# An attention and slot-expert layer on eight cores: the third group's W2 placed ahead of the fourth group's W1 and Wg, the slots read by a running softmax in two parts, and the weight ring begun in slots 0 to 2

**Profiler page.** One profiled execution on the slowest core, in us unless ns is written; L12 is line 12 of the kernel. 1 busy time (PEld: TensorE's weight loads), 2 busy tenths in 40 slices (PEclk: granted clock), 3 DMA queues, 4 the chain that ended last, 5 costly groups with the idle time before them and its releaser, 6 DMA issues.

```text
span 212.1 us, 3495 instructions; the slowest of 8 cores (207.3 to 212.1 us)
## 1 busy us (share of the span) xinstructions
PE 185.3 (87%) x1317; PEld 125.6 (59%) x1317; DVE 100.1 (47%) x268; ACT 68.2 (32%) x162; POOL 57.5 (27%) x86
## 2 busy tenths in 40 slices
PE   2959999999999999897799999999679696769982
PEld 2648698888898868675664242623551264445961
DVE  5359512777748999784814251022450230000663
ACT  2167460343242445685410402035313000000241
POOL 1208380039933667785001000000000000000043
PEclk9999988999999999999999999999979999999999
DMA  5999999999649579999999599999999999992002
GB/s 100 288 306 321 328 338 326 340 343 332 243 151 227 230 189 303 312 331 306 297 237 332 187 244 297 324 340 334 348 345 340 334 334 359 230 337 100 0 0 99
DMA packets 11797, 56.90 MB, mean 268 GB/s; under 512 B 1266, under 2 KB 3076, under 8 KB 6532
## 3 DMA queue, kind: packets, MB, share of 16 engines
q1 hardware_dynamic: 11780, 56.68, 83.9%
HBM read 56.15 MB, written 0.52 MB: 267 GB/s over the span
## 4 chain that ended last, share of the span: by engine, by line
PE 63%; DMA 13%; DVE 9%; POOL 5%; issue 4%; ACT 4%; SPq 0%; POOLq 0%; DVEq 0%
PE bank L1229 13%; DMA half<-in_experts 12%; PE bank L1478 12%; PE bank L1265 5%; PE bank L1514 4%; PE bank L1315 3%; PE bank L1274 3%; POOL small L480 2%; PE bank L1491 2%; PE bank L1403 2%; PE bank L1397 2%; PE bank L1338 2%; PE bank L1619 1%; PE bank L1286 1%; DMA cst<-in_cst 1%
## 5 line engine op out<-in xcount | busy, mean ns | idle before, releaser
L1478 PE MATMUL bank<-slot,small 128*1 128x512 f32 x232 | 26.3, 597 | 1.6 <-DMA slot<-in_experts 1.6
L1229 PE MATMUL bank<-wx 128*128 128x512 f32 (+1 forms) x108 | 25.1, 377 | 2.4 <-DVE wx L856 1.6
L557 POOL TENSOR_TENSOR slots<-small,cst 128x128 f32<-128x128 f32 x2 | 0.8, 409 | 87.8 <-ACT small L802 87.8
L1229 PEld LDWEIGHTS bank<-wx 128*128 128x128 f32 x108 | 18.3, 188 | 6.5 <-issue 2.7
L480 POOL TENSOR_TENSOR small<-small 128x2 f32<-128x2 f32 (+1 forms) x19 | 13.3, 700 | 16.0 <-DVE small L838 7.8
L1478 PEld LDWEIGHTS bank<-slot,small 128*1 128x1 f32 x232 | 5.3, 83 | 19.8 <-issue 15.9
L1397 PE MATMUL bank<-cst 128*128 128x128 f32 x115 | 16.1, 279 | 0.5 <-DVE small L1122 0.5
L1315 PE MATMUL bank<-wo,q 128*128 128x256 f32 x64 | 16.2, 384 | 0.1
L515 POOL TENSOR_TENSOR q<-q,st 128x256 f32<-128x256 f32 (+1 forms) x12 | 11.8, 993 | 15.9 <-DVE st L894 15.7
L1397 PEld LDWEIGHTS bank<-cst 128*128 128x128 f32 x115 | 12.7, 143 | 4.8 <-issue 4.7
L1101 DVE COPY slots<-bank 128x512 f32<-128x512 f32 x4 | 2.8, 692 | 25.8 <-PE bank L1478 25.8
(11 more groups left out here) (256 smaller groups left out, 334.4 us busy)
## 6 DMA issues: line engine op xcount, KB each, us to landing
slot<-in_experts SPq DMA_DIRECT2D x41, 1024.0 KB, 20.4
half<-in_experts SPq DMA_DIRECT2D x12, 512.0 KB, 19.4
slots<-in_wqkv SPq DMA_DIRECT2D x3, 512.0 KB, 8.3
x<-in_x SPq DMA_DIRECT2D x4, 256.0 KB, 8.3
slot<-in_experts SPq DMA_DIRECT2D x2, 512.0 KB, 21.9
wo<-in_wo SPq DMA_DIRECT2D x1, 512.0 KB, 10.7
result<-slots SPq DMA_DIRECT2D x4, 128.0 KB, 1.7
dwq<-in_d_wq SPq DMA_DIRECT2D x1, 256.0 KB, 8.9
```

The source lines that it names most:

```text
L1229: ins = nc.tensor.matmul(dst, wt[:, k, cols], r[:, k], start=n == 0, stop=n == 3 * KC - 1)
L1478: ins = nc.tensor.matmul(bank[2 * w + n][32 * j:32 * j + 1], hcur[:, part, e:e + 1], mats[j // 2][:, j % 2], start=part == 0, stop=part == ...
```

**Starting point.**

| | us |
|---|---|
| median of 3 runs | 214.45 (214.07 to 218.37) |
| the profiled execution's own time | 213.87 |
| its span on the slowest core (core 6) | 212.1 |
| spans of the 8 cores | 207.3 to 212.1 |
| TensorE busy in the span | 185.3 (87%) |
| VectorE, ScalarE, GpSimd busy | 100.1, 68.2, 57.5 |
| moved by DMA | 56.90 MB, mean 268 GB/s |

**Computes.**

```python
x = x + layernorm(gated_attention(layernorm(x)))     # a scan over 1024 rows, 8 heads; not touched by the change
x = x + layernorm(slot_ffn(layernorm(x)))

def slot_ffn(x):                                     # x: (4, 1024, 256); 16 slots, 16 experts, F = 1024
    o = slot_query + mha(slot_query, x, x, d_W...)   # 16 slots read all rows, 16 heads of 16
    h = layernorm(o)                                 # slot e goes to expert e
    u = silu(einsum('besd,edf->besf', h, e_W1) + e_b1)
    g = silu(einsum('besd,edf->besf', h, e_Wg) + e_bg)
    o = o + einsum('besf,efd->besd', u * g, e_W2) + e_b2
    return mha(x, o, o, c_W...)                      # each row reads the 16 slots: softmax over 16, 16 heads
```

**Change tried.** W2 of group 2 moves ahead of W1 and Wg of group 3, in the order of the weight pieces and on TensorE. After it 12 of the 16 slots are complete: their keys, values and scores, the row maxima, the exponentials and the sums are made there, ahead of group 3. After group 3 the same is done for the last 4 slots (`late`), and a running softmax joins the two parts: a common maximum, a factor for the early part, one sum and one reciprocal. Values are spread over heads on VectorE and no longer on ScalarE and GpSimd. The ring takes in slot 0 and leaves out slot 4, which now holds the rows, so that its pieces begin in slots 0, 1, 2; the piece kept aside early goes to slot 3, part of which is filled by copies that wait for the fourth piece's use, not the second's. Small products are written with repeated columns (`repeated`), and the dummy transposes are placed anew. In the diff "..." marks what is left out.

```diff
...
+READ_PARTS = ((0, NS - GROUP), (NS - GROUP, NS))
+READ_COLUMNS = (8 * (NS - GROUP), P)
...
-Y_BANK = (5, 0, 7, 3)
-T_BANK = (6, 1, 2, 6)
+Y_BANK = (0, 1, 7, 3)
+T_BANK = (4, 6, 5, 4)
 SLOT_BANK = (4, 0, 1, 2)
 PARK_BANK = (3, 5, 6, 7)
+HEAD_COPIES = 512 // (2 * CH * BJ)
 PIECE = 2048
 SMALL = 924
-MATRICES = [(0, 0), (0, 1), (1, 0), (1, 1), (0, 2), (2, 0), (2, 1), (1, 2), (3, 0), (3, 1), (2, 2), (3, 2)]
+MATRICES = [(0, 0), (0, 1), (1, 0), (1, 1), (0, 2), (2, 0), (2, 1), (1, 2), (2, 2), (3, 0), (3, 1), (3, 2)]
...
-RING = [n for n in range(1, SLOTS) if not FIRST_Q <= n < FIRST_Q + Q_SLOTS]
-READ_SLOTS = 2
-SLOT_OF = list(range(SLOTS)) + RING + RING[1:]
+ROWS_SLOT = 4
+RING = [n for n in range(SLOTS) if n != ROWS_SLOT and not FIRST_Q <= n < FIRST_Q + Q_SLOTS]
+READ_SLOTS = (ROWS_SLOT - 1, ROWS_SLOT)
+SLOT_OF = list(range(SLOTS)) + RING + RING
 SLOT_OF = SLOT_OF[:PIECES]
 assert len(SLOT_OF) == PIECES
-assert max(n for n in range(PIECES) if SLOT_OF[n] < READ_SLOTS) < 4 * MATRICES.index((GROUPS - 1, 2))
+PARK_SLOT = READ_SLOTS[0]
+PARKED = SLOT_OF.index(PARK_SLOT, SLOTS)
+assert max(n for n in range(PIECES) if SLOT_OF[n] in READ_SLOTS) < 4 * MATRICES.index((GROUPS - 2, 2))
...
+        u_sb, g_sb = (slots_words[:, ROWS_SLOT * PIECE + i * F:ROWS_SLOT * PIECE + (i + 1) * F] for i in range(2))
...
+        def repeated(t, n):
+            return t.unsqueeze(1).to_broadcast([P, n, t.shape[1]])
...
+            g, w = MATRICES[PARKED // 4]
+            sp.dma_start(whole[FIRST_Q], a["experts"][(3 * g + w) * 4 + PARKED % 4]).then_inc(piece_in[FIRST_Q], 16)
...
+            for n in range(SLOTS, PIECES):
+                if n != PARKED:
+                    piece(n)
...
             for i in range(PAIRS):
-                second = prob[i][:, HQ:2 * HQ].rearrange("p (th s) -> p th s", s=NS)
+                weight = prob[i][:, HQ:2 * HQ].rearrange("p (h s) -> p h s", s=NS)
+                (_, split), (_, end) = READ_PARTS
                 pool.wait_ge(f_rec, i + 1)
-                nc.gpsimd.tensor_tensor(second, second, trec[:, i, 16:32].unsqueeze(2).to_broadcast([P, 16, NS]),
+                nc.gpsimd.tensor_tensor(weight[:, :, 0:split], weight[:, :, 0:split],
+                                        early_rate[:, i, MH:2 * MH].unsqueeze(2).to_broadcast([P, MH, split]), ALU.mult)
+                nc.gpsimd.tensor_tensor(weight[:, :, split:end], late[:, i, 32 + MH * GROUP:].rearrange("p (h s) -> p h s", s=GROUP),
+                                        trec[:, i, MH:2 * MH].unsqueeze(2).to_broadcast([P, MH, GROUP]),
                                         ALU.mult).then_inc(f_norm_second, 1)
...
-            act.wait_ge(piece_used, 2)
+            act.wait_ge(piece_used, PARK_SLOT + 1)
             for i in range(2):
-                ins = nc.scalar.copy(whole[1][:, i * 512:(i + 1) * 512], bank[PARK_BANK[i]])
-            ins.then_inc(piece_in[1], 8)
+                ins = nc.scalar.copy(whole[PARK_SLOT][:, i * 512:(i + 1) * 512], bank[PARK_BANK[i]])
+            ins.then_inc(piece_in[PARK_SLOT], 8)
             def up_out(g):
-                act.wait_ge(piece_used, used(g, 0))
+                act.wait_ge(piece_used, max(used(g, 0), ROWS_SLOT + 1))
...
+            def early_exponent(i):
+                act.wait_ge(f_cen, i + 1)
+                weight = prob[i].rearrange("p (th s) -> p th s", s=NS)[:, :, 0:READ_PARTS[0][1]]
+                nc.scalar.activation(weight, weight, ACT.Exp, scale=SCALE_S).then_inc(f_exp, 1)
+            def late_exponent(i):
+                act.wait_ge(f_cen, PAIRS + i + 1)
+                nc.scalar.activation(late[:, i], late[:, i], ACT.Exp, scale=SCALE_S).then_inc(f_exp, 1)
+            down_out(2)
+            early_exponent(0)
+            early_exponent(1)
             up_out(3)
             silu_exp(3)
-            down_out(2)
             down_out(3)
...
-            f_exponent(1)
+            late_exponent(0)
             act.wait_ge(vp_done, 1)
-            nc.scalar.copy(vp.rearrange("p m n -> p (m n)"), bank[4]).then_inc(vp_made, 1)
+            nc.scalar.copy(vp.rearrange("p m n -> p (m n)"), bank[2]).then_inc(vp_made, 1)
             f_transposed(0)
+            late_exponent(1)
...
                                         ALU.subtract).then_inc(wq_lo_made, 1)
             def softmax_centre(b):
-                heads = bank[HEAD_BANK][:, 0:BJ * HEADS].rearrange("p (j h) -> p j h", h=HEADS)
+                heads = bank[HEAD_BANK].rearrange("p (j c w h) -> p j c w h", j=BJ, c=CH, h=2)[:, :, :, 0]
                 dve.wait_ge(sum_done, CH * (b + 1))
-                link(nc.vector.tensor_reduce(smx[:, b], heads, X, ALU.max))
-                nc.vector.tensor_tensor(att[:, b], heads, smx[:, b].unsqueeze(2).to_broadcast([P, BJ, HEADS]), ALU.subtract) \
...
-                    link(nc.vector.tensor_scalar(qht[:, m], bank[VT_BANKS[1]][:, m * NS:(m + 1) * NS], dbq_c[:, m:m + 1], None, ALU.add))
+                    link(nc.vector.tensor_scalar(qht[:, m], bank[VT_BANKS[1]][:, m * P:m * P + NS], dbq_c[:, m:m + 1], None, ALU.add))
                     ins = nc.vector.tensor_tensor(qbd[:, m].rearrange("p (h s) -> p h s", s=NS),
                                                   qht[:, m].unsqueeze(1).to_broadcast([P, 8, NS]),
                                                   mask8.unsqueeze(2).to_broadcast([P, 8, NS]), ALU.mult)
@@ -1089,10 +1102,10 @@
             nc.vector.tensor_tensor(shift_own, *shifts_of_half, ALU.add).then_inc(own_made, 1)
-            dve.wait_ge(piece_used, 2)
+            dve.wait_ge(piece_used, PARK_SLOT + 1)
             for i in range(2, 4):
-                ins = nc.vector.tensor_copy(whole[1][:, i * 512:(i + 1) * 512], bank[PARK_BANK[i]])
-            ins.then_inc(piece_in[1], 8)
+                ins = nc.vector.tensor_copy(whole[PARK_SLOT][:, i * 512:(i + 1) * 512], bank[PARK_BANK[i]])
+            ins.then_inc(piece_in[PARK_SLOT], 8)
             def gate_out(g):
                 dve.wait_ge(piece_used, used(g, 1))
@@ -1119,7 +1132,7 @@
                 dve.wait_ge(yt_done, g + 1)
                 mine = o2t[:, :, g * GROUP:(g + 1) * GROUP]
                 dve.wait_ge(slots_made, g + 1)
-                nc.vector.tensor_tensor(mine, mine, bank[1][:, 0:KC * GROUP].rearrange("p (k j) -> p k j", k=KC),
+                nc.vector.tensor_tensor(mine, mine, bank[1][:, 0:KC * P].rearrange("p (k n) -> p k n", k=KC)[:, :, 0:GROUP],
                                         ALU.add).then_inc(slots_made, 1)
             def own_low():
@@ -1148,40 +1161,81 @@
             silu(2)
             own_low()
             centre_output()
+            def spread(part, projected, bias, to, made):
+                count = READ_PARTS[part][1] - READ_PARTS[part][0]
+                for m in range(HM):
+                    nc.vector.scalar_tensor_tensor(out=to[m], in0=projected[:, m * READ_COLUMNS[part]:m * READ_COLUMNS[part] + 8 * count].rearrange("p (h s) -> p h s", h=8),
+                                                   scalar=bias[:, m:m + 1], in1=mask8.unsqueeze(2).to_broadcast([P, 8, count]),
+                                                   op0=ALU.add, op1=ALU.mult).then_inc(made, 1)
+            def spread_keys(part):
+                dve.wait_ge(kv_done, 2 * part + 1)
+                spread(part, bank[(4, 2)[part]], ckv_c[:, 0:HM],
+                       [kb[part][:, m].rearrange("p (h s) -> p h s", h=8) for m in range(HM)], kb_made)
+            def spread_values(part):
+                dve.wait_ge(kv_done, 2 * part + 2)
+                spread(part, bank[(7, 6)[part]], ckv_c[:, HM:2 * HM],
+                       [vb[:, m].rearrange("p (h s) -> p h s", h=8)[:, :, slice(*READ_PARTS[part])] for m in range(HM)], vb_made)
+            def early_weights(i):
+                return prob[i].rearrange("p (th s) -> p th s", s=NS)[:, :, 0:READ_PARTS[0][1]]
+            def early_centre(i):
+                count = READ_PARTS[0][1]
+                scores = bank[5 + i][:, 0:32 * count].rearrange("p (th s) -> p th s", s=count)
+                dve.wait_ge(f_s_done, i + 1)
+                link(nc.vector.tensor_reduce(tmx[:, i], scores, X, ALU.max))
+                nc.vector.tensor_tensor(early_weights(i), scores, tmx[:, i].unsqueeze(2).to_broadcast([P, 32, count]),
+                                        ALU.subtract).then_inc(f_cen, 1)
+            def early_sum(i):
+                dve.wait_ge(f_exp, i + 1)
+                link(nc.vector.tensor_reduce(tsum[:, i], early_weights(i), X, ALU.add))
+            def late_centre(i):
+                def by_product(t):
+                    return t.rearrange("p (a h) -> p a h", h=8)
+                scores = bank[4 + i].rearrange("p (a w h s) -> p a w h s", a=2 * HM, h=8, s=GROUP)[:, :, 0]
+                dve.wait_ge(f_s_done, PAIRS + i + 1)
+                link(nc.vector.tensor_reduce(by_product(tmx_all[:, i]), scores, X, ALU.max))
```

(172 more changed lines are left out.)

35 lines of the change are left out of this document (5 added, 30 removed).

**Estimate beforehand.** The weight stream, and behind it TensorE and the softmax chain, were taken to bound the end. From 214.45 us, 1.8 for the earlier W2 end and 1.1 for the tail came off, giving 211.5 us, range 208.9 to 214.4.

**Outcome.** The kernel now needs 1.4% less time.

| | before | changed |
|---|---|---|
| median in us | 214.45 (216.41 with a fourth execution of 218.79) | 210.91 (210.72, 210.81, 211.00 and 225.38) |
| ratio | 1 | 0.9859, 95% interval 0.9813 to 0.9905 |
| ratio on a further chip, C | 1 | 0.9812, 0.9726 to 0.9898 (210.36 against 215.42 us) |
| median on a further chip, B | 215.21 | 218.45, no interval |
| spans of the 8 cores in the profiled execution | 207.3 to 212.1 | 207.9 to 208.9 |

Medians are of all executions, but ratios and counts of core spans leave out those in which one die's cores ran slower than the other's at a lower clock, which are the one of 225.38 us (cores 2 and 3 at 0.88) and, on chip B, all of the changed kernel's but one of 218.47 us, so that chip B gives no interval (the kernel before took 214.32 to 216.43 us there).

A forecast was written before the change was run, and what follows sets the result against it.

The forecast's parts named there:

- Stream: Weight stream: its gap at 115 to 122 us shrinks, so it ends about 1.8 us earlier, near 190.6 us.
- The stall: Wg of group 0 waits about 1.5 us for copies into the kept piece's slot, carried to the row queries' end.
- TensorE behind the stream: TensorE's work through the last W2 ends near 192.6 us, behind the stream, 1.8 us earlier than before.
- The tail: Last W2 to last row product: 12.4 us against 13.9; tail 1.1 to 1.5 us shorter, 1.1 taken.
- The strongest way to slower: Idle SiLU wait ahead of last W2 drops TensorE's clock to 0.52, costing 4 us more: 215.5 us; slower by over 2%: 0.05.

**Why the prediction was right in its time and wrong about where the gain lay.**

**The measured outcome and its main cause.** The ratio is 0.9859 (interval 0.9813 to 0.9905), 1.4% less time; the medians went from 214.45 to 210.91 us, and 211.5 was forecast, within 2% with a chance of 0.71. The main cause is that the slow cores went; that the typical core got shorter is the smaller part. The time is that of the slowest core. On a chip where both kernels ran side by side (215.42 and 210.36 us), the slowest core's span fell by 4.3 us (212.9 to 208.6, means of the executions), and the spread from fastest to slowest core from 6.2 to 1.4 us. The mean of all cores fell by 2.2 us (210.0 to 207.8), and the cores that kept a mean clock of 0.96 or more by only 1.1 us (209.0 to 207.8). The spread is a matter of TensorE's clock and of waits for weights. Three parts of the change have a share in it, each by a run that leaves it out or puts the old one back:

- *The repeated columns.* With only the columns that are read, the otherwise unchanged new kernel took 214.64 us, ratio 1.0042 (0.9989 to 1.0094) to the kernel before on that chip: no gain was left. The changed kernel itself did not run there; with 14 dummy transposes more it took 209.73 us there, and with the old ring 212.40. On every core the clock fell behind the last W2 (to 0.50 all through 195 to 200 us on three of the eight), and that stage took 13.5 to 16.7 us instead of 13.05; one core fell behind the narrow head sums near 30 us and was 1.4 to 3.1 us late from there, as the slowest core of the kernel before was.
- *The order, with the two-part softmax and its dummy transposes.* With wide head sums and the new ring, but the rest as before, the kernel took 214.09 us against 210.36 on the same chip. There 48 of 56 core spans had a mean clock under 0.96, in the changed kernel none of 32. The new order and softmax, with the wide columns and either ring, had none under 0.96 in 200 spans, one further chip apart, which is told of below; the kernel before had 14 of 144 on the chip where it had fewest.
- *The ring.* With the old ring in the new order the kernel took 211.11 us against 210.36. Its mean core was 0.4 us faster, its spread 4.3 us instead of 1.4. Under the old order the new ring did not help the clock: 48 of 56 spans were under 0.96 with it and the wide head sums, 42 of 72 in the kernel before on the same chip.

**Stream.** The prediction had the weight stream end 1.8 us earlier, because the ring now waits for the first piece's use and not the third's. It ended 1.5 us earlier in the mean of the cores (189.2 to 187.7 us). Right. With the old ring under the new order the idle time of the stream at 110 to 132 us is back (4.2 us in the mean of the cores, against 2.7 on the same chip).

**The stall.** The prediction had Wg of group 0 wait 1.5 us for the copies that fill part of the slot of the piece set aside early; 1.41 us was measured. Right.

**TensorE behind the stream.** The prediction had the end of the W2 products pass from the stream to TensorE: right, TensorE waited 0.9 to 5.6 us for pieces before, and afterwards not at all on seven cores. It had them end at 192.6 us, 1.8 earlier than the 194.4 of the core it read; they ended at 192.08 on the slowest core, 2.3 earlier. This step missed in its base. The core it was read from, the slowest, started the expert stage at 114.92 us, 2.9 us behind the earliest. It alone had a clock of 0.50 at 31 to 33 us, among the narrow head sums (us, PE, PEld, DVE, ACT, POOL, PEclk, DMA share, GB/s):

```profile
32.00:33.00 1.00, 1.00 (x4) 0.81 (x3) 0.97 (x4) 0.00 (x0) 0.13 (x1) 0.50 1.06 320
```

The slowest core of the changed kernel started at 113.33 us, and 1.6 of the 2.3 us are that. The mean over the cores moved by 0.25 us only (191.7 to 191.45): in the typical core the new chain of TensorE is about as long as the old wait for weights.

**The tail.** From the last W2 product to the last row product the prediction had 12.4 us against 13.9; 13.05 was measured, a gain of 0.8 where 1.5 was worked out and 1.1 taken. The stage was forecast 0.65 us too short. Its chain of small operations, one pair of row tiles behind the other, takes 2.9 us a pair: the first pair's exponential starts at 197.28 us and the second's at 200.19, where the kernel before had 1.3 us between them (200.00 and 201.32). Which link of the chain was sized too small stays open, as the forecast gave only a range for all of them.

**The strongest way to slower.** The prediction had the clock fall in the idle SiLU wait ahead of the last W2 and cost 4 us. It did fall, on five of eight cores, and cost 1.5 us: with 14 dummy transposes in the wait the clock stayed at 1.00 on all eight cores and the stage from the last Wg product to the last W2 product took 10.3 us instead of 11.8. Mechanism right, size wrong.

**Luck in the sum.** On the slowest core the last row product ended at 205.13 us, where the forecast's steps give 205.0, but three misses cancel in that. From the first expert product to the last W2 product the forecast has 77.7 us (114.92 to 192.6), and 78.75 was measured, 1.05 more, with the 1.5 of the clock's fall in it; the read of the slots took 0.65 us more; and the earlier start, which the forecast did not have, gave 1.6 back.

**The way to slower that came.** It was not foreseen. On another chip the changed kernel took 218.45 us against 215.21. Four of its traced cores ran at a clock of 0.81 from about 148 us, and the other four from about 180 us; the kernel before has no trace there, but 55 of its 72 core spans had a mean clock under 0.96. At 0.81 W1 and Wg of group 3 took 8.58 us instead of 7.05, and from the first expert product to the last W2 product the four early cores needed 84.2 to 84.5 us, against 77.3 to 78.8 on the first chip. In the kernel before, on the first chip, two cores at 0.81 from 158 us needed 78.7 and 79.7 us, hardly more than the other six (76.7 to 79.5): they waited 0.9 and 2.9 us for pieces, the six 2.2 to 5.6. That fits a chain that has lost its slack behind the stream, but as the clock also fell some 9 us later there, it isn't shown that this is the whole of the difference.

**What the head's part was.** The prediction gave the widened head sums and queries no term. With them alone in the kernel before, all cores started the expert stage at 111.8 to 113.7 us, and the ratio was 0.9967 (0.9924 to 1.0010), a small gain that the interval does not separate from none.

What stays open: whether it is the order itself, the rest of the two-part softmax or the dummy transposes placed with it that keep the clock from falling to 0.81, as they were not run apart; and why on one chip the clock falls there in most executions of all three kernels tried.

**What to carry to other kernels.**

On many cores the time is the slowest core's, so read every core's span, start of stage and clock before taking a base for a sum (here the core that was read started 2.9 us behind the earliest): a stage that is late on one core may be late for a cause that the change removes by a side effect. Where TensorE's work is small or waits, columns that nobody reads and dummy transposes in a wait can be worth more than a shorter chain (with only the columns that are read, this kernel had no gain left); try taking them out before the gain is put down to the new order. And a chain moved from behind the weight stream onto TensorE has lost its slack, so it wants trying on more than one chip.

**What the runs showed of the hardware.**

- A granted clock of 0.81, between the two levels of 0.50 and 1.00, held from about 160 us to the end of the span, but for stretches that fell lower. In the kernel before it was there on two of eight cores. Core 1 of it (us, PE, PEld, DVE, ACT, POOL, PEclk, DMA share, GB/s):

```profile
158.00:160.00 2.00, 2.00 (x20) 0.48 (x16) 0.00 (x0) 0.00 (x0) 0.00 (x0) 0.81 1.01 319
...
195.00:205.00 10.00, 9.48 (x60) 8.54 (x60) 6.64 (x14) 3.15 (x8) 2.49 (x4) 0.81 0.00 0
```

  There the last W2 product to the last row product takes 15.5 us instead of 13.9. The Trainium skill, "TensorE: Matmul & The Clock Gate", Part 1 (the HAM clock gate), has a limiter of peak current that takes a whole die to 13/16 of 2.4 GHz and holds it while the load lasts. The trace agrees with the level, 0.81, and with the holding. It does not agree on the die: cores 0 and 1 ran at 0.81 from 160 to 170 us while cores 2 and 3 of the same die ran at 1.00. In these runs neighbouring cores (0 and 1, 2 and 3, and so on) had it together: in nine executions of the kernel before on one chip, both cores of a pair had a mean clock under 0.96 in 21 cases, and one alone in none.
- In the kernel without repeated columns the clock read 0.50 in a stretch of narrow matrix products in which TensorE counts as busy all the time (5.00 of 5.00 us on core 4, 195 to 200 us). Eight products of 32 columns took 1.89 us there; with 128 columns, at the full clock, they take 1.06 and 1.05 us.
- The same idle wait of 2.10 us was followed by a fall of the clock on five of eight cores and by none on three. With 14 dummy transposes in it, none of eight fell.
